# One block for preparation and attention, with batch 1 prepared first and the pieces in reverse order

### Which function is being tuned?

```python
def attn(x):                       # x is layernormed
    q, k, v = heads(x @ Wq), heads(x @ Wk), heads(x @ Wv)
    q, k = rope(rmsnorm(q) * qw), rope(rmsnorm(k) * kw)
    a = softmax(causal(q @ k.T / 4))
    return merge(a @ v) @ Wo
def ffn(x):                        # tlin(x, w, s) = (x @ w.T) * s
    h = silu(tlin(x, w1, s1)) * tlin(x, w2, s2)
    h = gelu(tlin(gelu(tlin(h, h1, t1)), h2, t2))
    return tlin(h, w3, s3)
x = x + layernorm(attn(layernorm(x)))
x = x + layernorm(ffn(layernorm(x)))
```

### What was edited?

- Preparation and attention share one block, and the skipped attention for large scores moves into a branch of the feed-forward's block. PSUM tiles become views of one shared tensor; attention's first three score groups each wait only for the last reader of the banks that they take, and the last two tiles' transposes, hi parts and lo parts are done between them.
- The batch that attention takes second (batch 1) is prepared first, and the pieces of a batch from the last to the first. The parts of unit 0 are loaded back in that order while batch 0 is prepared.
- The input is loaded and its statistics are taken by pieces of 4 tiles (before: loads of 8, the first two statistics over 8).
- V is written in strips of 32 columns with ones as padding, stored in DRAM for all units and loaded piece by piece; before, it stayed in SBUF (the second batch went through DRAM) and GpSimd copied it into strips.
- The cosine and sine tables come from the host in the layout that they have in SBUF.
- In attention the loads for the next unit are issued ahead of the stores of the output; weights are rounded in quarters of a chunk, two chunks in each of the first five units.

```diff
-        prep(nc, g, ...)            # a block of its own
-        unbounded_attention(...)    # a block of its own
-        attention(...)              # a block of its own
+        first = prep(...); heads = attention(..., first)
+        with nc.Block() as block:
+            def _(sp):
+                first.sync(sp)
+                heads.load_chunk(sp, 0)
+                heads.sync(sp)
+            def _(act):
+                first.scalar(act)
+                heads.scalar(act)
...
# preparation, the queue of SP
+        load_x(0)
+        for j, w in enumerate((wq, wk, wv)):
+            sp.dma_start(W[:, :, j * D:(j + 1) * D], ...)
+        load_x(1)
+        sp.dma_start(C[:], cos).then_inc(tab_in, 16)
+        sp.dma_start(S[:], sin).then_inc(tab_in, 16)
-                        sp.dma_start(C[:], cos.rearrange("(t p) d -> p t d", p=P)).then_inc(tab_in, 16)
-                        sp.dma_start(S[:], sin.rearrange("(t p) d -> p t d", p=P)).then_inc(tab_in, 16)
...
+        def load(it):
+            sp.wait_ge(parts_out[1], (it + 1) * 64)
+            sp.wait_ge(v_out[1], (it + 1) * 16)
+            load_pair_piece(sp, qk_parts, g.QT, g.KT, 0, piece_of(it), g.kq_in[piece_of(it)])
+            load_v_piece(sp, v_all, g.V, 0, piece_of(it), g.v_in[piece_of(it)])
+        for it in range(NPIECE):
+            store_v(it, 0)
+            if it > NQT:
+                load(it - 1)
+            store_parts(it, 0)
+            store_v(it, 1)
+            store_parts(it, 1)
+        sp.wait_ge(parts_out[0], NPIECE * 64)
+        sp.wait_ge(v_out[0], NPIECE * 16)
+        load(NPIECE - 1)
...
# VectorE ahead of the tiles
-                half_stats(0)              # 8 tiles
-                dve.wait_ge(tab_in, 64)    # then the tables
-                half_stats(1)              # 8 tiles
+        all_stats(0)                       # 4 tiles
+        factors(0)
+        all_stats(1)                       # 4 tiles
+        dve.wait_ge(tab_in, 64)            # then the tables
+        factors(1)
...
# attention, TensorE
+        pe.wait_ge(prepared.v_ready, prepared.n)
+        scores(0, 0)
+        pe.wait_ge(prepared.xnT_ready, prepared.n)
+        scores(0, 1)
+        prepared.turn_qk(pe, prepared.n - 2)
+        pe.wait_ge(prepared.rb_ready, prepared.n)
+        pe.wait_ge(prepared.sq_ready, prepared.n)
+        scores(0, 2)
...
# attention, the queue of SP
+            wait_apart(sp, passed, o_ready, at(u, NQT, i + 1))
+            if load:
+                load_v_piece(sp, v_all, V, u + 1, piece, v_in[piece])
+            for h in range(QH):
+                sp.dma_start(attn_t[b]..., o_norm[i % 2]...).then_inc(o_out[i % 2], 16)
...
# attention, VectorE
+                if i < chunks:
+                    for quarter in range(4):
+                        round_weights(2 * u + i, quarter)
```

More of the change, by code:

```diff
@@ L52 @@
 W_CHUNKS = (2 * D * HID + 2 * HID * HID + HID * D) // P // W_CHUNK
[L53 to L54 removed]
+WSTEPS = 12
+NPIECE = B * NQT
 class Shared:
@@ L216, in build @@
         g.V = work("V", [P, TPB, QH, STRIP])
[L219 to L228, removed]
+        g.o_sb = [work(f"o_sb{i}", [P, QW]) for i in range(2)]
+        g.den = work("den", [P, QW])
+        g.o_norm = [work(f"o_norm{i}", [P, QW]) for i in range(2)]
+        g.staged = work("staged", [P, W_CHUNK])
+        g.probs = [work(f"probs{i}", [P, 2 * QW]) for i in range(NPB)]
+        after = Arena(nc, work_at)
         g.Wo = after("Wo", [P, DC, D])
@@ L241, in build @@
         g.xfT = after("xfT", [P, DC, QW])
[L242 to L324, removed]
@@ L325, in prep @@
+        first = prep(nc, g, Arena(nc, weights_at), work_at, Arena(nc, work.at), x, wq, wk, wv, qw, kw, cos, sin,
+                     qk_parts, v_all)
+        heads = attention(nc, g, x, wo, wffn, w1s, w2s, h1s, h2s, w3s, qk_parts, v_all, attn_t, first)
         with nc.Block() as block:
@@ L375, in _ @@
-                pool.memset(g.V[:], 1.0).then_inc(pads_ready, 1)
-                def body(it, first, last):
-                    for j in range(TG):
-                        s = j % 2
-                        pool.wait_ge(rb_ready, at(it, TG, j + 1))
-                        pool.tensor_tensor(rc[:, s, :], ra[:, s, :], rb[:, s, :], ALU.add).then_inc(rc_ready, 1)
-                        pool.wait_ge(rc_ready, at(it, TG, j + 1))
-                        pool.wait_ge(ri_ready, at(it, TG, j + 1))
-                        wait(pool, tq_ready, at(it, TG, j - 1))
-                        pool.tensor_tensor(rd[:, s, :].rearrange("p (g d) -> p g d", d=HD),
-                                           rc[:, s, :].rearrange("p (g d) -> p g d", d=HD),
-                                           ri[:, s, :].unsqueeze(2).to_broadcast([P, 2 * H, HD]),
-                                           ALU.mult).then_inc(rd_ready, 1)
@@ L459, in _ @@
-                put_hi(NG - 1, TG - 1)
+                first.scalar(act)
+                heads.scalar(act)
+            @block.tensor
+            def _(pe):
+                first.tensor(pe)
+                heads.tensor(pe)
             @block.vector
             def _(dve):
-                step = Chain(dve, passed, dve_step)
-                def half_stats(half):
-                    ts = slice(2 * half * TG, 2 * (half + 1) * TG)
-                    dve.wait_ge(x_in[half], 16)
-                    for t in range(ts.start, ts.stop):
-                        step.add(nc.vector.bn_stats(stats[:, t, :], X[:, t, :]))
-                    step.join()
-                    for t in range(ts.start, ts.stop):
-                        step.add(nc.vector.bn_aggr(mv[:, t, :], stats[:, t, :]))
-                    step.join()
-                    dve.nop().then_inc(var_ready, 1)
-                    dve.wait_ge(std_ready, half + 1)
-                    step(nc.vector.reciprocal(rstd[:, ts], std[:, ts]))
-                    nc.vector.scalar_tensor_tensor(out=nmr[:, ts], in0=mv[:, ts, 0], scalar=-1.0, in1=rstd[:, ts],
-                                                   op0=ALU.mult, op1=ALU.mult).then_inc(norm_ready, 1)
@@ new lines, in rotate @@
+def rotate(nc, qk, ra, rb, t1, t2):
+    half = HD // 2
+    qk4, ra4, rb4 = (t.rearrange("p (k h d) -> p k h d", k=2, d=HD) for t in (qk, ra, rb))
+    nc.vector.tensor_tensor(ra4, qk4, t1.unsqueeze(2).to_broadcast([P, 2, H, HD]), ALU.mult)
+    for a in range(2):
+        ins = nc.vector.tensor_tensor(
+            rb4[:, :, :, a * half:(a + 1) * half], qk4[:, :, :, (1 - a) * half:(2 - a) * half],
+            t2[:, :, a * half:(a + 1) * half].unsqueeze(2).to_broadcast([P, 2, H, half]), ALU.mult)
+    return ins
@@ L621, in load_quad_piece, with load_v_piece @@
+def load_v_piece(sp, v_all, V, u, piece, landed):
+    keys = slice(piece * KPQ, (piece + 1) * KPQ)
+    sp.dma_start(V[:, keys], v_all.rearrange("u p k (h e) -> u p k h e", e=STRIP)[u, :, keys]).then_inc(landed, 16)
 def load_quad_piece(sp, qk_parts, QT, KT, u, piece, landed):
@@ new lines, in attention, with sem, sum_flags, put_flag @@
+def attention(nc, g, x, wo, wffn, w1s, w2s, h1s, h2s, w3s, qk_parts, v_all, attn_t, prepared):
+    QT, KT, V, kq_in, v_in, passed, bank = g.QT, g.KT, g.V, g.kq_in, g.v_in, g.passed, g.bank
+    ctx = g.ctx
+    def sem(name):
+        return ctx.enter_context(nc.semaphore(name))
+    o_sb, den, o_norm, staged, probs = g.o_sb, g.den, g.o_norm, g.staged, g.probs
+    p_s = [g.psum[:, 2 * QW * i:2 * QW * (i + 1)] for i in range(NSB)]
+    p_o = [bank[6], bank[7]]
+    w_in = sem("w_staged")
+    w_step = sem("w_step")
+    scores_ready = sem("scores_ready")
+    probs_ready = sem("probs_ready")
+    masked = sem("masked")
+    probs_used = sem("probs_used")
+    o_copied = sem("o_copied")
+    den_ready = sem("den_ready")
+    rden_ready = sem("rden_ready")
+    o_ready = sem("o_ready")
+    o_out = [sem(f"o_out{i}") for i in range(2)]
+    NDMA = 16 * 16
+    p_flag = bank[2][0:1, 0:1]
+    s_in = sem("s_in")
+    ones_ready = sem("ones_ready")
+    worst_ready = sem("worst_ready")
+    summed = sem("summed")
+    def sum_flags(pe):
+        pe.wait_ge(worst_ready, 1)
+        pe.wait_ge(ones_ready, 1)
+        pe.matmul(p_flag, g.worst[:], g.ones[:], start=True, stop=True).then_inc(summed, 1)
+    def put_flag(dve):
+        dve.wait_ge(summed, 1)
+        nc.vector.scalar_tensor_tensor(out=g.fine[0:1, :], in0=p_flag, scalar=0.0, in1=g.qk_small_f[0:1, :],
+                                       op0=ALU.is_le, op1=ALU.mult)
+    first = mix_first(nc, g, x, attn_t, [bank[0], bank[1]], "_m", sum_flags, put_flag)
+    def load_chunk(sp, chunk):
+        sp.dma_start(staged[:], wffn[chunk]).then_inc(w_in, 16)
+    def sync(sp):
+        for s in range(2):
+            sp.nop().then_inc(o_out[s], 64)
+        def load_weights(chunk):
+            wait_apart(sp, passed, w_step, at(chunk, WSTEPS, WSTEPS))
+            load_chunk(sp, chunk)
+        def load_qk(u, piece):
+            wait_apart(sp, passed, scores_ready, at(u, NGR, LAST[piece] + 1))
```

(251 more changed lines are left out.)

1120 lines of the change are left out of this document (478 added, 642 removed).

### What did one profiled run look like?

One profiled execution on the slowest core, in us unless ns is written; L12 is line 12 of the kernel. 1 busy time (PEld: TensorE's weight loads), 2 busy tenths in 40 slices (PEclk: granted clock), 3 DMA queues, 4 the chain that ended last, 5 costly groups with the idle time before them and its releaser, 6 DMA issues. The chain is left out here.

```text
span 1395.8 us, 25169 instructions
## 1 busy us (share of the span) xinstructions
PE 1323.1 (95%) x7554; PEld 829.7 (59%) x7554; DVE 740.0 (53%) x1340; ACT 754.4 (54%) x1019; POOL 201.1 (14%) x394
## 2 busy tenths in 40 slices
PE   5996699999999999999499999999999999999996
PEld 3664233333333333333388888888888888888885
DVE  5986035446374534343673573845628466383633
ACT  3765599999999999999231221312213122231311
POOL 2675122222231313221000000000000000000000
PEclk9998699999999999999799999999999999999999
DMA  5467324343433223320210010100101001010000
GB/s 147 151 203 230 112 63 136 111 122 102 131 99 116 78 89 98 91 78 5 61 53 0 1 46 0 45 0 0 45 0 45 0 7 38 0 45 0 0 16 17
DMA packets 72220, 90.19 MB, mean 65 GB/s; under 512 B 17120, under 2 KB 49504, under 8 KB 70752
## 3 DMA queue, kind: packets, MB, share of 16 engines
q1 hardware_dynamic: 71088, 88.16, 21.2%
q10 hardware_dynamic: 1072, 1.31, 0.3%
HBM read 62.16 MB, written 27.26 MB: 64 GB/s over the span
## 5 line engine op out<-in xcount | busy, mean ns | idle before, releaser
L989 ACT ACTIVATE probs<-p_sc 128x1024 f32<-128x1024 f32 (+1 forms) x576 | 505.8, 1024 | 9.3 <-PE p_sc L1009 6.5
L1028 PE MATMUL p_o<-probs,V 128*32 128x512 f32 (+3 forms) x2560 | 326.4, 542 | 0.0
L1009 PEld LDWEIGHTS p_sc<-QT,KT 64*128 64x128 f32 x1280 | 113.2, 187 | 254.4 <-ACT probs L989 224.7
L1009 PE MATMUL p_sc<-QT,KT 64*128 64x512 f32 (+3 forms) x1280 | 226.9, 423 | 20.2 <-ACTq L982 15.8
L1476 ACT ACTIVATE temp<-bank,S_scales 128x512 f32<-128x512 f32 x128 | 86.6, 688 | 293.4 <-PE bank L1402 291.0
L1402 PE MATMUL bank<-ha_s,Wr 128*128 128x512 f32 x1024 | 240.6, 396 | 0.0
L1402 PE MATMUL bank<-hb_s,Wr 128*128 128x512 f32 x1024 | 240.2, 395 | 0.0
L1402 PEld LDWEIGHTS bank<-ha_s,Wr 128*128 128x128 f32 x1024 | 192.9, 188 | 44.8
L1402 PEld LDWEIGHTS bank<-hb_s,Wr 128*128 128x128 f32 x1024 | 192.1, 188 | 45.0
L1078 DVE COPY o_sb<-p_o 128x512 f32<-128x512 f32 x32 | 22.0, 688 | 287.7 <-PE p_o L1028 287.7
L947 POOL TENSOR_SCALAR_AFFINE_SELECT probs<-probs 128x256 f32<-128x256 f32 (+1 forms) x288 | 112.2, 408 | 393.3 <-ACT probs L989 385.6
(11 more groups left out here) (98 smaller groups left out, 898.5 us busy)
## 6 DMA issues: line engine op xcount, KB each, us to landing
QT<-qk_parts SPq DMA_DIRECT2D x256, 64.0 KB, 2.3
KT<-qk_parts SPq DMA_DIRECT2D x256, 64.0 KB, 2.2
staged<-wffn SPq DMA_DIRECT2D x11, 1024.0 KB, 4.8
qk_parts<-hi SPq DMA_DIRECT2D x32, 256.0 KB, 2.4
qk_parts<-lo SPq DMA_DIRECT2D x32, 256.0 KB, 2.7
X<-x SPq DMA_DIRECT2D x4, 1024.0 KB, 7.6
attn_t<-o_norm SPq DMA_DIRECT2D x128, 32.0 KB, 1.6
at_in<-attn_t SPq DMA_DIRECT2D x8, 512.0 KB, 3.7
```

Of the source, the lines that this page charges most:

```text
L989: nc.scalar.activation(probs[i % NPB][:, 0:n], p_s[i % NSB][:, 0:n], ACT.Exp).then_inc(probs_ready, 1)
L1009: ins = pe.matmul(p_s[i % NSB][:, n * QW + c:n * QW + c + w], KT[rows, h // 2, kb * P:(kb + 1) * P], QT[rows, h // 2, qt * QW + q0:qt * QW ...
L1028: ins = pe.matmul(p_o[order % 2][h * STRIP:(h + 1) * STRIP, q0:q0 + w], V[:, kb, h, :], probs[i % NPB][:, n * QW + c:n * QW + c + w], star ...
```

### How long did it take before?

| what | value |
|---|---|
| time, median of 3 (lowest, highest) | 1399.56 us (1398.79, 1399.74) |
| the profiled execution: its time, its span | 1397.56 us, 1395.8 us |
| PE busy | 1323.1 us (95%) |
| ACT busy | 754.4 us (54%) |
| DVE busy | 740.0 us (53%) |
| exponentials (L989) | 576 of them, 505.8 us busy, 9.3 us idle before them |
| feed-forward matmuls (L1402) on the chain that ended last | 47% of the span |

### What happened to the run time?

The edit cost 1.6% of the run time.

| what | before | after |
|---|---|---|
| time, median of 4 (lowest, highest) | 1399.65 us (1398.79, 1401.7) | 1422.99 us (1416.54, 1426.71) |
| the profiled execution: its time, its span | 1397.56 us, 1395.8 us | 1416.54 us, 1414.7 us |

The ratio is 1.016 (95% interval 1.0121 to 1.0198): the kernel became slower by 23 us, against a forecast of 25 us faster. The profiled execution is the quickest of the four.

A forecast was written before the change was run, and what follows sets the result against it. Attention was taken as bound by ScalarE's exponentials, the feed-forward by TensorE. Sum: 1399.6 - 6 (start) - 20 (border) - 2.5 (clock) + 4 (late keys) = 1375 us, range 1365 to 1389.

The forecast's parts named there:

- the change leaves both streams as they are: Attention's ScalarE exponentials and the feed-forward's TensorE work: claimed to stay unchanged, so no time was put on them.
- the start: Start of preparation: half the first load, sooner tables and four tiles of statistics less take off about 6 us.
- the border: Between preparation and attention: the first exponential follows the last square by some 3 us, 20 us less.
- way to a slower time: Padded V stores and waits for landed stores choke SP's queue, stalling preparation and attention: about 1405 us; slower given 0.04.
- The clock: At attention's start, granted at 0.60 before: a clock that never falls gives about 2.5 us more off.
- The late keys of the first unit: Attention catches up with the first piece's keys, stored and loaded last, some 19 us after it starts: 4 us added.

### Why was the prediction wrong?

**The main cause.** The kernel was slower because the sync queue (SP) issues its work in order, and the change put a long wait for VectorE ahead of the next unit's key loads. After the first and the second output of a unit, SP loads the next chunk of weights into the one buffer, and for that it waits until VectorE has rounded the chunk that lies there, which VectorE has only just begun. The kernel before also waits for a rounding ahead of each weight load, but at places where SP stood in no such wait; there too the key loads come ahead of the stores of the output. After the change SP waited 56.5 us so, and TensorE 27.2 us for keys (3.2 before).

In the profiled executions the exponentials began 18.1 us sooner, took 35.0 us longer from first to last (549.4 against 514.4), and what follows grew by 2.0. With a second buffer, which takes away the wait alone, the kernel took 1401.1 us and not 1423.0. That is 2.7 us above the kernel before that ran beside it (ratio 1.0026), where the change was 23.3 above (1.016); in the profiled executions it gave back 14.7 of the 35.0 us. Moving the loads back to their places in the kernel before also took the wait away, but gave 11 us only (1412.1 us): VectorE then waited 7.6 us for weights, and the second thing below stayed.

**The failed step: "the change leaves both streams as they are".** The forecast summed the start and the border and took attention's exponentials, which had idled 9.3 us in all, as given. They idled 39.5 us after. The work itself had hardly changed (507.9 us busy with exponentials, 505.8 before); what fed it had. In three units of the kernel before, keys already came up to 1.6 us late. The step should have followed each transfer of a unit through SP's order, and asked what each wait in it stands behind. The forecast's way to a slower time did name SP's queue, but with other waits (landed stores of padded V) and 1405 us.

**A second thing that was not in the sum: weights rounded in quarters.** Twelve operations of 512 columns in place of three of 2048 delay VectorE's next output, and SP loads the last keys behind that. With two buffers and whole rounding the kernel took 1389.1 us, 12.0 less than with two buffers alone, and the stretch of exponentials 13.8 less (520.9 against 534.7), so this weighs nearly as much as the wait. A rounding took VectorE 8.7 us in quarters and 6.2 whole. A subtraction takes 0.69 us for 512 columns and 2.29 for 2048, so four quarters take 0.47 more. The same holds for the copy and the maximum, which makes 1.4 of the 2.5 us; most of the rest is idle time between the operations, each of which waits for the one before. The Trainium skill ("VectorE: DVE Perf Modes", the section on the TRN2 errata) has a fixed cost for every VectorE or ScalarE instruction that reads SBUF, which one large tile pays once and small ones each time; the 0.69 and 2.29 us of the subtractions agree.

**The start: right, but lost again in the preparation.** 6 us were forecast; the first tile's reduction came 5.1 us sooner (17.80 against 22.88 us). But ScalarE squared the last tile at 131.49 us, 1.5 later than before: from that reduction to that square the preparation took 113.7 us, and 107.1 before. The sum had V's stores through DRAM at nothing, and only the way to a slower time had them. ScalarE waited 10.4 us, in two waits, for V strips to be stored. With a second pair of buffers for the strips and the weight loads moved behind, the first exponential came at 136.2 us, and at 136.3 without these buffers: the waits, 10.3 us, were then for the stores of lo. Ahead of these stores SP issues loads of attention's first keys. Why they land late, the order or the load of the DMA engines (busy 0.93 of the time from 120 to 130 us, 0.80 before the change), was not taken apart.

**The border: right.** The first exponential was to follow the last square by some 3 us, which takes off 20; it followed by 3.7 us (23.3 before), 19.6 less. That it came 18.1 us sooner in all, and not 26, is the preparation's loss.

**The clock: wrong.** It was to stay up at the border, for 2.5 us. It was granted at 0.62 of full speed on average from 130 to 140 us, so for a part at the lower of its two levels, after TensorE had stood 4.6 us until the last V copies were made.

**The late keys of the first unit: right.** 4 us were set for the wait for its last piece; it was 3.3.

**V through DRAM in attention: little.** Without the reload (unit 0's V in every unit) the change took 1415.9 us and not 1423.0, and with two buffers 1396.9 and not 1401.1: 7 and 4 us, near the noise, as the intervals of the ratios overlap in both pairs.

With the two things about the weights put right, the change is 8 us faster than the kernel before (1389.1 against 1397.4, ratio 0.9936, interval 0.9914 to 0.9959). In that kernel's profiled execution the first exponential came 17.1 us sooner and not 26, the exponentials took 520.9 us against 514.4, and what follows them grew by 2.8. What makes up these last two was not taken apart.

### What carries over to other kernels?

Read an in-order issuing queue as an engine of its own: list, for one round of the loop, every wait in it and what stands behind that wait, and put no wait for computation ahead of a load that another engine needs soon. If a load must wait for its buffer, give it a second one: here that took away ten waits of about 6 us in the queue and gave back 15 to 22 us. A stream that is full in the profile but shows small waits for transfers has little slack there, and an earlier start of it gains nothing if its inputs come later.

### What did the runs show of the hardware?

TensorE's granted clock fell at late keys. In the changed kernel groups of four score matmuls, which take 0.73 us at most places, took 1.22 us behind each of the eight longest waits for keys (1.97 to 3.68 us), at once or one group later, and behind none of the other five (up to 1.32 us). The kernel before has no group above 0.93 us from 175 to 660 us. Two of the waits, at 221.28 and 295.03 us, show both cases (TensorE's timeline):

```profile
221.28 1.22 PE L994 MATMUL psum<-QT,KT 64*128 64x512 f32 x4 [3.25 <-DMA KT<-qk_parts]
...
297.00 1.22 PE L994 MATMUL psum<-QT,KT 64*128 64x512 f32 x4
```

From 175 to 244 us the clock was granted at 0.93 (1.00 before the change), and from 296 to 300 us at 0.57. What this cost beside the waits was not taken apart.

```profile
175.00:244.00 69.00, 62.84 (x449) 21.51 (x453) 35.78 (x44) 59.21 (x69) 11.65 (x30) 0.93 0.40 107
```

Issuing is not small beside moving when many transfers follow one another: a piece's QT and KT loads (16 transfers of 64 KB) take 7.6 us to issue (283.47 to 291.04 us), while one lands 2.4 us after its issue, and a weight chunk, as many bytes in one transfer, 5.6 us after (the page's transfers: size, median us to landing):

```profile
QT<-qk_parts SPq DMA_DIRECT2D x256, 64.0 KB, 2.4
KT<-qk_parts SPq DMA_DIRECT2D x256, 64.0 KB, 2.4
staged<-wffn SPq DMA_DIRECT2D x11, 1024.0 KB, 5.6
```

The Trainium skill ("DMA: Bandwidth & Descriptors", Issuing engines are not separate DMA queues) says that starting transfers on several engines saves only the sequencer's time, which is usually small beside the transfer. One of these loads agrees, with about 0.5 us to issue and 2.4 to land; for the 16 of a piece the measurement differs.
